# Attention matmuls padded to the full 128x128 form, output blocks turned in pairs

## The chip, the cores and the metric

The kernel runs on one core of one Trainium2 chip. The metric is the device time of one execution in microseconds (us). Before the change three runs gave a median of 2785.61 us (2781.79 to 2786.69).

## The reference, cut to what matters

The program is a whole perceiver layer; the change touches its cross-attention. With 16 batches of 64 tokens, 16 heads and 1601 context rows of 64 channels:

```python
kv_rope = kv_c * cos[None] + _rotate_half(kv_c) * sin[None]
q_r = jnp.einsum('bshq,hqr->bhsr', q_big, W_qr)
k_r = jnp.einsum('bld,hdr->bhlr', kv_rope, W_kr)
scores = jnp.einsum('bhsr,bhlr->bhsl', q_r, k_r)
attn = jax.nn.softmax(scores, axis=-1)
ctx_c = jnp.einsum('bhsl,bld->bhsd', attn, kv_rope)
```

After it come a gated delta-rule attention, a SwiGLU stage and a quantised feed-forward stage, which the change leaves alone.

## The kernel before

A fold stage turns the query weights and the key weights into one query of 64 channels per head, so that scores are query times rotated context row. It leaves the queries split in a high part (partitions 0 to 63 of `q_split`) and a low part (64 to 127). `attention_phase` then goes over the 16 batches. All engines run their own instruction lists and meet at semaphores; the order on each engine is written by hand. Batch 0 is written out, batches 1 to 12 are a loop of two batches a turn, the last three are written out again.

A batch (`main`) works on 13 tiles of 128 context rows, the last of 65 (`LAST`). Its 13 slots are software-pipelined:

- Scores (L662, L663, `scores`): in two halves of 512 query columns, a 128-row matmul of the doubled keys `k_hi` with the split queries, then a 72-row matmul of `k_lo` (64 rows) and eight rows that subtract each query's maximum. ScalarE takes the exponential (L766) into `probs`.
- The rest of each probability that bf16 loses is subtracted on VectorE or GpSimd into `probs_lo` (L827, L588), half the tiles each.
- Sums (L678, L679, L688): probabilities as stationary operand times the values, 65 or 64 columns, 24 matmuls a tile.

Into these slots `plan` weaves work for the neighbouring batches, called units, which share two PSUM banks `ps_r` in turn; a unit may not start on TensorE before VectorE has released the bank two units back (`r_used`):

- "turn" (L623, L627): four units that transpose the next batch's keys, in slots 0 and 1; the 65-row tile is followed by a transpose of 8 rows, to fill the padded width.
- "fin" (L642): two units in slot 2 that transpose the last batch's outputs, four 64-channel blocks of 128 queries each; ScalarE copies the high part (L741), VectorE subtracts the low one (L808).
- "max" (L632): 32 units in slots 2 to 10 that compute next-batch scores in rough form, 64 rows times 402 columns, whose maximum over the columns VectorE takes (L798). Four stand in slot 2, 28 in slots 3 to 10. In a slot of four, two stand directly behind the two score halves and two behind the sums; in a slot of three the last place is left out.
- "row" (L636): one unit in slot 11 that turns the eight columns of maxima into eight rows; VectorE spreads them into `q_max` (L805).

After the last tile VectorE scales the sums (L830, L832). SyncE loads the context two batches ahead (L516, L517) and copies the queries for the max units (L523). `attention_out_phase` (L858, L859) multiplies the result by the output weights.

Of the kernel before, what the change touches and what calls it, by code (L numbers as in the profile page):

```python
# [14 lines left out]
P = 128  # L15
# [406 lines left out]
def attention_phase(nc, ctx_in, cos_in, sin_in, ident, q_split):  # L422
# [9 lines left out]
    with ExitStack() as ctx:  # L432
# [5 lines left out]
        v_hi = m.sb("a_v_hi", [P, 2, KT, XC + 1], BF16)  # L438
        v_lo = m.sb("a_v_lo", [P, 2, KT, XC], BF16)
        k_hi = m.sb("a_k_hi", [P, 2, KT * P], F32R)  # L440
        k_lo = m.sb("a_k_lo", [XC + 8, 2, KT * P], F32R)
        q_max = m.sb("a_q_max", [XC + 8, 2, XH * T], F32R)
        probs = m.sb("a_probs", [P, 2, XH * T])
        probs_lo = m.sb("a_probs_lo", [P, 3, XH * T], BF16)
        chunk_max, row_max = m.sb("a_chunk_max", [P, 8, 4]), m.sb("a_row_max", [P, 8])
        minus_sel = m.sb("a_minus_sel", [P, 8])
        recip, outs = m.sb("a_recip", [P, 8]), m.sb("a_outs", [P, 8, XC])
        ps_r = [m.ps(f"a_ps_r{r}", [P, 512]) for r in range(2)]
# [6 lines left out]
                 "c_hi_ready").split()  # L455
        s = {k: m.sem("a_" + k) for k in names}
        block = ctx.enter_context(nc.Block())
        PREP, FIN = 4 + 32 + 1, 2
        POOL_TILES = [0, 2, 4, 6, 8, 10]
        DVE_TILES = [k for k in range(KT) if k not in POOL_TILES]  # L460

# [43 lines left out]
        @block.sync  # L505
        def _(sp):
            full = (KT - 1) * P
            sp.wait_ge(s["setup"], 5)
            for dst, src in ((cosines, cos_in), (sines, sin_in)):
                sp.dma_start(dst[:, 0:KT - 1, :], src[0:full, :].rearrange("(j p) d -> p j d", p=P)).then_inc(s["tables_loaded"], 16)  # L510
                sp.dma_start(dst[0:LAST, KT - 1, :], src[full:L, :]).then_inc(s["tables_loaded"], 16)

            def load_kv(n):
                sp.wait_ge(s["rope_step"], n * 3)
                seq = ctx_in[bass.ds(n, 1)].rearrange("b l d -> (b l) d")
                sp.dma_start(kv[:, 0:KT - 1, :], seq[0:full, :].rearrange("(j p) d -> p j d", p=P)).then_inc(s["kv_loaded"], 16)  # L516
# [12 lines left out]

            def main(n, p, tile, before, after, after2):  # L530
                if after2:
                    load_kv(n + 2)
                if after:
                    load_q(n + 1, 1 - p, tile + p, before)

            over_batches(sp, main, prep0, lambda: None)

        @block.gpsimd
        def _(pool):
# [2 lines left out]
            nc.gpsimd.memset(sines[:, KT - 1, :], 0.0).then_inc(s["setup"], 1)  # L542
            nc.gpsimd.memset(minus_sel[:], 0.0).then_inc(s["setup"], 1)
            nc.gpsimd.memset(v_hi[:, :, :, XC:XC + 1], 1.0).then_inc(s["setup"], 1)
            pool.wait_ge(s["setup"], 5)

            nc.gpsimd.affine_select(out=minus_sel[:], in_=minus_sel[:], compare_op=ALU.not_equal, fill=-1.0, base=-XC,
                                    pattern=[[-1, 8]], channel_multiplier=1).then_inc(s["sel_ready"], 1)
            pool.wait_ge(s["tables_loaded"], 64)
            half = XC // 2  # L550

            def rope_products(n, first):
                pool.wait_ge(s["kv_loaded"], n * 32 + 32)
                if not first:
                    pool.wait_ge(s["vals_ready"], n * 2)
                nc.gpsimd.tensor_tensor(by_cos[:], kv[:], cosines[:], ALU.mult).then_inc(s["rope_step"], 1)
                nc.gpsimd.tensor_tensor(by_sin[:, :, 0:half], kv[:, :, half:XC], sines[:, :, 0:half], ALU.mult).then_inc(s["rope_step"], 1)
                nc.gpsimd.tensor_tensor(by_sin[:, :, half:XC], kv[:, :, 0:half], sines[:, :, half:XC], ALU.mult).then_inc(s["rope_step"], 1)
# [53 lines left out]
        def _(pe):  # L612
            def r_use(what, u, first, p, served, served_tile):

                kind, j, _ = what
                bank = ps_r[u % 2]
                pe.wait_ge(s["r_used"], first + max(u - 1, 0))
                if kind == "turn":
                    if j == 0:
                        pe.wait_ge(s["keys_ready"], served + 1)  # L620
                    for k in range(4 * j, min(4 * j + 4, KT)):
                        o = (k % 4) * P
                        last = nc.tensor.transpose(bank[:, o:o + width(k)], keys2[0:width(k), k].rearrange("p a d -> p (a d)"),  # L623
                                                   ident[0:width(k), 0:width(k)])
                        if k == KT - 1:

                            last = nc.tensor.transpose(bank[:, o + LAST:o + LAST + 8], keys2[0:8, k].rearrange("p a d -> p (a d)"), ident[0:8, 0:8])  # L627
                elif kind == "max":
                    rows, c = j // 4, j % 4
                    if j == 0:  # L630
                        pe.wait_ge(s[f"q_loaded{p}"], served_tile * 16 + 16)
                    last = nc.tensor.matmul(bank[:, 0:MC], q_max[0:XC, p, rows * P:(rows + 1) * P], k_hi[0:XC, p, c * MC:(c + 1) * MC],  # L632
                                            start=True, stop=True)
                elif kind == "row":
                    pe.wait_ge(s["max_ready"], served + 1)
                    last = nc.tensor.matmul(bank[XC:XC + 8, 0:P], row_max[:], ident[:], start=True, stop=True)  # L636
                else:
                    if j == 0:
                        pe.wait_ge(s["outs_ready"], served + 1)
# [90 lines left out]
        def _(act):  # L730
            def hi_copy(what, u, first, p, served, served_tile):

                kind, j, _ = what
                bank = ps_r[u % 2]
                act.wait_ge(s["r_filled"], first + (u + 1))
                if kind == "turn":
                    o = j * 512
                    n_cols = min(512, LPAD - o)
                    nc.scalar.activation(k_hi[:, p, o:o + n_cols], bank[:, 0:n_cols], ACT.Copy).then_inc(s["k_hi_ready"], 1)
                else:  # L740
                    nc.scalar.activation(q_of(slice(0, XC), served_tile, p, slice(8 * j, 8 * j + 8)),  # L741
                                         bank[0:XC, :].rearrange("p (h t) -> p h t", t=T), ACT.Copy).then_inc(s["c_hi_ready"], 1)
# [38 lines left out]
        @block.vector  # L781
        def _(dve):
            for p in range(2):
                last = nc.vector.memset(k_lo[XC:XC + 8, p, :].bitcast(F32), 1.0)
            last.then_inc(s["ones_ready"], 1)

            def r_use(what, u, first, p, served, served_tile):
                kind, j, _ = what
# [8 lines left out]
                elif kind == "max":  # L797
                    nc.vector.tensor_reduce(chunk_max[:, j // 4, j % 4:j % 4 + 1], bank[:, 0:MC], AX_X, ALU.max).then_inc(s["r_used"], 1)  # L798
                    if j == 31:
                        dve.wait_ge(s["r_used"], first + (u + 1))  # L800
                        nc.vector.tensor_reduce(row_max[:], chunk_max[:], AX_X, ALU.max).then_inc(s["max_ready"], 1)
                elif kind == "row":
                    rows = bank[XC:XC + 8, 0:P].unsqueeze(1).to_broadcast([8, 8, P])
                    sel = minus_sel[XC:XC + 8, :].unsqueeze(2).to_broadcast([8, 8, P])
                    nc.vector.tensor_tensor(q_max[XC:XC + 8, p, :].rearrange("p (j q) -> p j q", q=P), rows, sel, ALU.mult).then_inc(s["r_used"], 1)  # L805
                else:
                    dve.wait_ge(s["c_hi_ready"], served * 2 + (j + 1))
                    nc.vector.tensor_tensor(q_of(slice(XC, P), served_tile, p, slice(8 * j, 8 * j + 8)),  # L808
                                            bank[0:XC, :].rearrange("p (h t) -> p h t", t=T),
                                            q_of(slice(0, XC), served_tile, p, slice(8 * j, 8 * j + 8)), ALU.subtract).then_inc(s["r_used"], 1)  # L810

            def prep0():
                dve.wait_ge(s["sel_ready"], 1)
                dve.wait_ge(s["ones_ready"], 1)
                for u in range(PREP):
                    what = ("turn", u, u) if u < 4 else ("max", u - 4, u) if u < 36 else ("row", 0, u)
                    r_use(what, u, 0, 0, 0, 0)
# [1422 lines left out]
```

## Time and profile before

| | before |
|---|---|
| median of the runs shown | 2785.61 us |
| span of the profiled execution, first to last instruction | 2783.3 us |
| TensorE busy, mean granted clock | 2275.0 us (82%), 0.705 |
| VectorE busy | 1320.1 us (47%) |
| ScalarE busy | 879.4 us (32%) |
| GpSimd busy | 713.0 us (26%) |

PE is TensorE's matmul row, PEld its weight load, DVE VectorE, ACT ScalarE, POOL GpSimd, SP SyncE. A granted clock of 1.00 is 2.4 GHz and one of 0.50 is 1.2 GHz. A matmul's record goes from its start to the end of its output, and records overlap, so the cost of one in a row of many is read from start to start.

### The profile page before, as it was taken

Reading aid. Unit: us, or ns where it says so; the run is one execution under the profiler, and the core shown is the slowest. Engines: PE = TensorE matmul, PEld = TensorE weight load, DVE = VectorE, ACT = ScalarE, POOL = GpSimd, SP = SyncE. Lnnn points to the kernel's source line nnn. Section 1 sums busy time; section 2 is a strip of 40 time slices with the busy share of each in tenths; the row PEclk is TensorE's granted clock in tenths of the full one; section 3 lists DMA queues with packets and bytes.
Section 4 is the critical chain, followed back from the end, with each engine's and each line's share of the span. In section 5 each row is a group of like instructions: output and inputs, shape, how many; then the busy total and the mean of one; then the engine's idle time right before and its main releaser. Section 6 shows DMA issues by size and latency. Waiting matters only on the chain. (4 is left out here: it accounts for less than half of the span.)

```text
span 2783.3 us, 48329 instructions
## 1 busy us (share of the span) xinstructions
PE 2275.0 (82%) x18595; PEld 1668.8 (60%) x18596; DVE 1320.1 (47%) x1947; ACT 879.4 (32%) x1096; POOL 713.0 (26%) x890
## 2 busy tenths in 40 slices
PE   4859999999999999999637888888888888887564
PEld 3535555555555555565426777777777777777552
DVE  3336544444444444430233555555555555554457
ACT  2223222222222222220132444444444444443325
POOL 0024323233323233210033333333323333322000
PEclk7568656656565655565566888888888888888676
DMA  1120000000000000000001111111111111110010
GB/s 55 53 50 11 11 11 16 11 11 11 10 11 11 11 11 5 4 1 0 2 17 24 24 23 23 23 23 23 23 23 23 23 23 23 23 18 13 32 40 16
DMA packets 210473, 52.96 MB, mean 19 GB/s; under 512 B 184060, under 2 KB 207420, under 8 KB 210364
## 3 DMA queue, kind: packets, MB, share of 16 engines
q1 hardware_dynamic: 210364, 51.33, 8.8%
q8 instruction: 90, 1.47, 0.2%
q14 instruction: 19, 0.16, 0.0%
HBM read 39.75 MB, written 7.34 MB: 17 GB/s over the span
## 5 line engine op out<-in xcount | busy, mean ns | idle before, releaser
L798 DVE TENSOR_REDUCE a_chunk_max<-a_ps_r 128x1 f32<-128x402 f32 x512 | 285.8, 574 | 375.4 <-PE a_ps_r L632 374.5
L766 ACT ACTIVATE a_probs<-a_ps_s 128x1024 f32<-128x1024 f32 (+1 forms) x208 | 212.9, 1023 | 717.9 <-PE a_ps_s L663 717.9
L1598 DVE SCALAR_TENSOR_TENSOR d_conv<-d_pj,d_taps,d_conv 128x496 f32<-128x496 f32 (+5 forms) x384 | 279.4, 732 | 267.1 <-ACT d_conv L1461 258.1
L588 POOL TENSOR_TENSOR a_probs_lo<-a_probs 128x1024 bf16<-128x1024 f32 x96 | 181.7, 1892 | 679.4 <-ACT a_probs L766 671.5
L632 PE MATMUL a_ps_r<-a_k_hi,a_q_max 64*128 64x402 f32 x512 | 310.2, 636 | 28.8 <-DVE q_split L808 20.5
L662 PE MATMUL a_ps_s<-q_split,a_k_hi 128*128 (+2 forms) x416 | 277.4, 667 | 1.3 <-DVE a_q_max L805 1.3
L632 PEld LDWEIGHTS a_ps_r<-a_k_hi,a_q_max 64*128 64x128 f32 x512 | 132.3, 272 | 211.8 <-DVE a_chunk_max L798 164.2
L663 PE MATMUL a_ps_s<-a_q_max,a_k_lo 72*128 72x512 f32 (+1 forms) x416 | 225.5, 542 | 0.7 <-issue 0.7
L1461 ACT ACTIVATE d_conv<-d_pj,d_taps 128x512 f32<-128x512 f32 (+1 forms) x128 | 87.1, 680 | 308.3 <-PE d_pj L1251 308.2
L678 PE MATMUL a_ps_acc<-a_v_hi,a_probs 128*128 128x65 bf16 (+1 forms) x1664 | 178.0, 224 | 0.1
L679 PE MATMUL a_ps_acc<-a_v_lo,a_probs 128*128 128x64 bf16 (+1 forms) x1664 | 177.9, 224 | 0.0
L662 PEld LDWEIGHTS a_ps_s<-q_split,a_k_hi 128*128 128x128 f32 (+1 forms) x416 | 104.1, 250 | 103.1 <-issue 98.2
L827 DVE TENSOR_TENSOR a_probs_lo<-a_probs 128x1024 bf16<-128x1024 f32 (+1 forms) x112 | 136.8, 1221 | 45.9 <-ACT a_probs L766 45.9
L678 PEld LDWEIGHTS a_ps_acc<-a_v_hi,a_probs 128*128 128x128 bf16 (+1 forms) x1664 | 157.0, 120 | 0.5 <-issue 0.5
L679 PEld LDWEIGHTS a_ps_acc<-a_v_lo,a_probs 128*128 128x128 bf16 (+1 forms) x1664 | 156.0, 119 | 0.2
L1179 POOL TENSOR_TENSOR d_decay_m<-d_decay,d_mult 128x1024 f32<-128x1024 f32 x16 | 30.4, 1900 | 418.9 <-DVE d_mult L1616 418.9
L688 PEld LDWEIGHTS a_ps_acc<-a_v_hi,a_probs_lo 128*128 128x128 bf16 (+1 forms) x1664 | 84.7, 117 | 62.1 <-issue 59.4
L663 PEld LDWEIGHTS a_ps_s<-a_q_max,a_k_lo 72*128 72x128 f32 (+1 forms) x416 | 115.0, 277 | 6.9 <-issue 4.3
L1294 PE MATMUL d_r<-ident,d_vs 96*128 96x96 f32 x256 | 39.3, 317 | 93.6 <-DVE d_vn L1639 70.1
L688 PE MATMUL a_ps_acc<-a_v_hi,a_probs_lo 128*128 128x65 bf16 (+1 forms) x1664 | 113.7, 225 | 0.6 <-DVE a_probs_lo L827 0.6
L1260 PE MATMUL d_r<-d_head_sel,d_sq 128*128 128x2 f32 x256 | 72.7, 353 | 32.6 <-ACT d_yb L1488 25.0
L1294 PEld LDWEIGHTS d_r<-ident,d_vs 96*128 96x128 f32 x256 | 31.7, 184 | 100.6 <-DVE d_vn L1639 73.2
(358 smaller groups left out, 4839.0 us busy)
## 6 DMA issues: line engine op xcount, KB each, us to landing
a_kv<-in_ctx_dram SPq DMA_DIRECT2D x16, 384.0 KB
a_q_max<-q_split SPq DMA_DIRECT2D x16, 256.0 KB, 3.3
inv_back<-d_inv_both SPq DMA_DIRECT2D x16, 256.0 KB, 2.0
d_x_both<-inv_back SPq DMA_DIRECT2D x128, 32.0 KB, 2.4
d_raw_v<-in_L_attn_Wv_dram SPq DMA_DIRECT2D x16, 192.0 KB, 2.5
d_raw_g<-in_L_attn_Wg_dram SPq DMA_DIRECT2D x16, 192.0 KB, 2.5
d_raw_o<-in_L_attn_Wo_dram SPq DMA_DIRECT2D x16, 192.0 KB, 2.5
f_wq<-in_L_xattn_Wq_dram SPq DMA_DIRECT2D x8, 256.0 KB
```

The lines of the kernel that those rows point to most:

```text
L588: nc.gpsimd.tensor_tensor(probs_lo[0:w, k % 3, :], probs[0:w, (k + p) % 2, :], upper[0:w, (k + p) % 2, :], ALU.subtract).then_inc(s["lo_po ...
L632: last = nc.tensor.matmul(bank[:, 0:MC], q_max[0:XC, p, rows * P:(rows + 1) * P], k_hi[0:XC, p, c * MC:(c + 1) * MC], start=True, stop=True)
L662: nc.tensor.matmul(out, k_hi[:, p, k * P:k * P + w], q, start=True, stop=False)
L663: last = nc.tensor.matmul(out, k_lo[:, p, k * P:k * P + w], q_max[:, p, half * 512:(half + 1) * 512], start=False, stop=True)
L678: nc.tensor.matmul(out, weights, v_hi[0:w, p, k, :], start=(k == 0 and j % 4 == 0), stop=False, skip_group_check=True)
L679: nc.tensor.matmul(out[:, 0:XC], weights, v_lo[0:w, p, k, :], start=False, stop=False, skip_group_check=True)
L688: last = nc.tensor.matmul(acc[:, j // 4, j % 4], probs_lo[0:w, k % 3, j * P:(j + 1) * P], v_hi[0:w, p, k, :], start=False, stop=(k == KT - ...
L766: nc.scalar.activation(probs[0:width(k), (k + p) % 2, :], ps_s[(k + p) % 2][0:width(k), :], ACT.Exp).then_inc(s["exp_done"], 1)
L798: nc.vector.tensor_reduce(chunk_max[:, j // 4, j % 4:j % 4 + 1], bank[:, 0:MC], AX_X, ALU.max).then_inc(s["r_used"], 1)
L827: nc.vector.tensor_tensor(probs_lo[0:w, k % 3, :], probs[0:w, (k + p) % 2, :], upper[0:w, (k + p) % 2, :], ALU.subtract).then_inc(s["lo_dv ...
L1461: nc.scalar.activation(conv[t % 2][0:rows, toks], PJ[0:rows, toks], ACT.Copy, scale=taps[0:rows, t, TAPS - 1:TAPS]).then_inc(s["tap3"], 1)
L1598: ins = nc.vector.scalar_tensor_tensor(out=dst, in0=src[:, :, 0:T - d], scalar=taps[0:rows, t, TAPS - 1 - d:TAPS - d], in1=dst, op0=ALU.mu ...
```

## The change

The max matmul reads 96 rows instead of 64: rows 64 to 95 of `q_max` are set to zero once, and the doubled keys stand there in `k_hi`. The eight maximum rows move from partitions 64 to 71 to 96 to 103, so that the second score matmul has 104 rows instead of 72. The row unit's stationary operand has 128 columns, of which 120 are zero, instead of 8. The last key tile is filled up to 72 rows by loading the last seven context rows again, with a small DMA for each table and each batch, so that the extra 8-row transpose goes. There is one fin unit instead of two: four transposes that each turn two 64-channel blocks at once, with two copies and two subtractions on one bank.

```diff
-        PREP, FIN = 4 + 32 + 1, 2
+        PREP, FIN = 4 + 32 + 1, 1
-            sp.wait_ge(s["setup"], 5)
+            sp.wait_ge(s["setup"], 7)
...
+                sp.dma_start(dst[LAST:LAST + REPEAT, KT - 1, :], src[L - REPEAT:L, :]).then_inc(s["tables_loaded"], 16)
...
+                sp.dma_start(kv[LAST:LAST + REPEAT, KT - 1, :], seq[L - REPEAT:L, :]).then_inc(s["kv_loaded"], 16)
...
+            nc.gpsimd.memset(row_max[:], 0.0).then_inc(s["setup"], 1)
+            pool.wait_ge(s["setup"], 6)
+            nc.gpsimd.memset(q_max[XC:MROW, :, :].bitcast(F32), 0.0).then_inc(s["setup"], 1)
+            pool.wait_ge(s["setup"], 7)
...
-                    last = nc.tensor.matmul(bank[:, 0:MC], q_max[0:XC, p, rows * P:(rows + 1) * P], k_hi[0:XC, p, c * MC:(c + 1) * MC],
+                    last = nc.tensor.matmul(bank[:, 0:MC], q_max[0:MROW, p, rows * P:(rows + 1) * P], k_hi[0:MROW, p, c * MC:(c + 1) * MC],
...
-                    last = nc.tensor.matmul(bank[XC:XC + 8, 0:P], row_max[:], ident[:], start=True, stop=True)
+                    last = nc.tensor.matmul(bank[:, 0:P], row_max[:], ident[:], start=True, stop=True)
...
-                        last = nc.tensor.transpose(bank[0:XC, k * P:(k + 1) * P], outs[:, 4 * j + k, :], ident[:])
+                        last = nc.tensor.transpose(bank[:, k * P:(k + 1) * P], outs[:, 2 * k:2 * k + 2, :].rearrange("p o d -> p (o d)"), ident[:])
...
+                    for odd in range(2):
+                        nc.scalar.activation(blocks_of(slice(0, XC), served_tile, p, odd),
+                                             bank[odd * XC:(odd + 1) * XC, :].rearrange("p (i h t) -> p i h t", h=2, t=T), ACT.Copy).then_inc(s["c_hi_ready"], 1)
```

On TensorE, slot 2 of the loop's first batch, from its first score half to the first sums, stood so before (names are output<-inputs, sizes those of the output):

```order
L662 MATMUL a_ps_s<-q_split,a_k_hi 128x512
L663 MATMUL a_ps_s<-a_q_max,a_k_lo 128x512
L617 REGISTER_ALU
L642 MATMUL a_ps_r<-ident,a_outs 64x128 x4
L662 MATMUL a_ps_s<-q_split,a_k_hi 128x512
L663 MATMUL a_ps_s<-a_q_max,a_k_lo 128x512
L617 REGISTER_ALU
L642 MATMUL a_ps_r<-ident,a_outs 64x128 x4
L685 ISA
L688 MATMUL a_ps_acc<-a_v_hi,a_probs_lo 128x65 x8
```

and with the change the same place stands so:

```order
L670 MATMUL a_ps_s<-q_split,a_k_hi 128x512
L671 MATMUL a_ps_s<-a_q_max,a_k_lo 128x512
L629 REGISTER_ALU
L650 MATMUL a_ps_r<-ident,a_outs 128x128 x4
L670 MATMUL a_ps_s<-q_split,a_k_hi 128x512
L671 MATMUL a_ps_s<-a_q_max,a_k_lo 128x512
L629 REGISTER_ALU
L639 ISA
L640 MATMUL a_ps_r<-a_k_hi,a_q_max 128x402
L693 ISA
L696 MATMUL a_ps_acc<-a_v_hi,a_probs_lo 128x65 x8
```

The first max matmul has moved up into the place of the second fin unit; three instead of four are left behind the sums of this slot. In all later slots the order of the matmuls is as before.

## Rows read from the trace of the kernel before

**Rows 1.** The page, 40 slices: TensorE's granted clock in tenths.
```profile
PEclk7568656656565655565566888888888888888676
```

**Rows 2.** Windows, batch 0 and batches 1 to 14: busy time, clock, DMA, GB/s.
```profile
226.60:270.70 44.10, 43.19 (x417) 27.73 (x418) 29.07 (x45) 16.71 (x19) 23.36 (x12) 0.94 0.05 11
270.70:1190.00 919.30, 870.99 (x5790) 525.49 (x5790) 437.15 (x683) 231.53 (x277) 295.78 (x164) 0.61 0.05 10
```

**Rows 3.** Timeline of DVE: batch ends 0 and 14 (start, us, [idle <-releaser]).
```profile
270.72 0.21 DVE L830 RECIPROCAL a_recip<-a_ps_acc 128x8 f32<-128x8 f32 x1 [0.51 <-PE a_ps_acc L688]
...
1197.09 0.21 DVE L830 RECIPROCAL a_recip<-a_ps_acc 128x8 f32<-128x8 f32 x1 [0.51 <-PE a_ps_acc L688]
```

**Rows 4.** Windows of batch 0 (first two) and batch 1; PE PEld DVE ACT POOL.
```profile
237.10:266.80 29.70, 29.38 (x284) 17.30 (x283) 22.22 (x36) 9.54 (x10) 16.24 (x9) 1.00 0.07 15
266.80:270.70 3.90, 3.90 (x71) 2.99 (x68) 2.46 (x3) 2.41 (x3) 0.00 (x0) 1.00 0.00 0
270.70:281.20 10.50, 8.52 (x74) 5.91 (x74) 7.15 (x12) 4.83 (x9) 10.14 (x5) 0.91 0.13 27
281.20:330.50 49.30, 49.30 (x264) 27.73 (x264) 21.92 (x35) 8.97 (x9) 11.82 (x8) 0.50 0.04 9
330.50:336.60 6.10, 6.10 (x90) 4.71 (x88) 2.54 (x4) 3.00 (x3) 0.00 (x0) 0.72 0.01 3
```

**Rows 5.** Timeline of PE, then PEld, in batch 6, clock 0.50.
```profile
638.34 0.70 PE L632 MATMUL a_ps_r<-a_k_hi,a_q_max 64*128 64x402 f32 x1
638.97 0.79 PE L662 MATMUL a_ps_s<-q_split,a_k_hi 128*128 x1
639.56 0.63 PE L663 MATMUL a_ps_s<-a_q_max,a_k_lo 72*128 72x512 f32 x1
640.12 0.70 PE L632 MATMUL a_ps_r<-a_k_hi,a_q_max 64*128 64x402 f32 x1
...
639.13 0.33 PEld L663 LDWEIGHTS a_ps_s<-a_q_max,a_k_lo 72*128 72x128 f32 x1
640.12 0.28 PEld L632 LDWEIGHTS a_ps_r<-a_k_hi,a_q_max 64*128 64x128 f32 x1 [0.65 <-DVE a_chunk_max L798]
```

**Rows 6.** Timeline of PE in batch 0, clock 1.00.
```profile
237.08 0.50 PE L662 MATMUL a_ps_s<-q_split,a_k_hi 128*128 128x512 f32 x1
...
237.74 0.44 PE L632 MATMUL a_ps_r<-a_k_hi,a_q_max 64*128 64x402 f32 x1
238.11 0.50 PE L662 MATMUL a_ps_s<-q_split,a_k_hi 128*128 128x512 f32 x1
```

**Rows 7.** Timeline of PE: score matmuls in a row, clock 0.50, then 1.00.
```profile
227.64 0.63 PE L662 MATMUL a_ps_s<-q_split,a_k_hi 128*128 128x512 f32 x1
228.07 0.63 PE L663 MATMUL a_ps_s<-a_q_max,a_k_lo 72*128 72x512 f32 x1
...
269.03 0.40 PE L662 MATMUL a_ps_s<-q_split,a_k_hi 128*128 128x512 f32 x1
269.26 0.40 PE L663 MATMUL a_ps_s<-a_q_max,a_k_lo 72*128 72x512 f32 x1
```

**Rows 8.** Timeline of DVE and PE: the wait in slot 2 of batch 1.
```profile
277.91 1.28 DVE L808 TENSOR_TENSOR q_split<-a_ps_r,q_split 64x512 f32 x2 [1.75 <-ACT q_split L741]
278.74 2.58 PE L632 MATMUL a_ps_r<-a_k_hi,a_q_max 64*128 64x402 f32 x4 [1.48 <-DVE q_split L808]
```

**Rows 9.** Windows at the start of batch 0.
```profile
226.00:228.00 2.00, 1.38 (x3) 1.16 (x4) 0.57 (x1) 0.00 (x0) 0.00 (x0) 0.50 0.00 0
...
232.00:234.00 2.00, 1.72 (x24) 1.18 (x21) 0.46 (x1) 1.56 (x3) 1.92 (x2) 1.00 0.04 8
```

**Rows 10.** Timelines of POOL and SP at the start of the attention.
```profile
180.53 0.15 POOL L540 MEMSET a_kv<- 128x64 f32 x1 [178.97 <-POOLq L52]
189.82 1.93 POOL L556 TENSOR_TENSOR a_by_cos<-a_kv,a_cos 128x832 f32<-128x832 f32 x1 [8.45 <-DMA a_kv<-in_ctx_dram]
...
182.72 1.40 SPq L511 DMA_DIRECT2D a_sin<-in_sin_dram  x1
```

More of the change, by code:

```diff
@@ L27 @@
 LPAD = 4 * MC
+REPEAT = LPAD - L
+MROW = 96
 class Pools:
@@ L440, in attention_phase @@
         k_hi = m.sb("a_k_hi", [P, 2, KT * P], F32R)
-        k_lo = m.sb("a_k_lo", [XC + 8, 2, KT * P], F32R)
-        q_max = m.sb("a_q_max", [XC + 8, 2, XH * T], F32R)
+        k_lo = m.sb("a_k_lo", [MROW + 8, 2, KT * P], F32R)
+        q_max = m.sb("a_q_max", [MROW + 8, 2, XH * T], F32R)
         probs = m.sb("a_probs", [P, 2, XH * T])
         probs_lo = m.sb("a_probs_lo", [P, 3, XH * T], BF16)
-        chunk_max, row_max = m.sb("a_chunk_max", [P, 8, 4]), m.sb("a_row_max", [P, 8])
+        chunk_max, row_max = m.sb("a_chunk_max", [P, 8, 4]), m.sb("a_row_max", [P, P])
         minus_sel = m.sb("a_minus_sel", [P, 8])
@@ L472, in q_of, with blocks_of @@
             return q_split[parts, bass.ds(tile, 1), heads, p * T:(p + 1) * T].rearrange("p n h t -> p (n h) t")
+        def blocks_of(parts, tile, p, odd):
+            heads = q_split[parts, bass.ds(tile, 1), :, p * T:(p + 1) * T].rearrange("p n h t -> p (n h) t")
+            return heads.rearrange("p (i o h) t -> p i o h t", o=2, h=2)[:, :, odd]
         def width(k):
@@ L544, in _ @@
             nc.gpsimd.memset(v_hi[:, :, :, XC:XC + 1], 1.0).then_inc(s["setup"], 1)
-            pool.wait_ge(s["setup"], 5)
-            nc.gpsimd.affine_select(out=minus_sel[:], in_=minus_sel[:], compare_op=ALU.not_equal, fill=-1.0, base=-XC,
+            nc.gpsimd.memset(row_max[:], 0.0).then_inc(s["setup"], 1)
+            pool.wait_ge(s["setup"], 6)
+            nc.gpsimd.memset(q_max[XC:MROW, :, :].bitcast(F32), 0.0).then_inc(s["setup"], 1)
+            pool.wait_ge(s["setup"], 7)
+            nc.gpsimd.affine_select(out=minus_sel[:], in_=minus_sel[:], compare_op=ALU.not_equal, fill=-1.0, base=-MROW,
                                     pattern=[[-1, 8]], channel_multiplier=1).then_inc(s["sel_ready"], 1)
-            pool.wait_ge(s["tables_loaded"], 64)
+            pool.wait_ge(s["tables_loaded"], 96)
             half = XC // 2
             def rope_products(n, first):
-                pool.wait_ge(s["kv_loaded"], n * 32 + 32)
+                pool.wait_ge(s["kv_loaded"], n * 48 + 48)
                 if not first:
@@ L621, in r_use @@
                     for k in range(4 * j, min(4 * j + 4, KT)):
[L622 to L627, printed above, removed]
+                        o, w = (k % 4) * P, P if k < KT - 1 else LAST + REPEAT
+                        last = nc.tensor.transpose(bank[:, o:o + w], keys2[0:w, k].rearrange("p a d -> p (a d)"), ident[0:w, 0:w])
                 elif kind == "max":
@@ L740, in hi_copy @@
                 else:
-                    nc.scalar.activation(q_of(slice(0, XC), served_tile, p, slice(8 * j, 8 * j + 8)),
-                                         bank[0:XC, :].rearrange("p (h t) -> p h t", t=T), ACT.Copy).then_inc(s["c_hi_ready"], 1)
+                    for odd in range(2):
+                        nc.scalar.activation(blocks_of(slice(0, XC), served_tile, p, odd),
+                                             bank[odd * XC:(odd + 1) * XC, :].rearrange("p (i h t) -> p i h t", h=2, t=T), ACT.Copy).then_inc(s["c_hi_ready"], 1)
             def keys_twice(n):
@@ L783, in _ @@
             for p in range(2):
-                last = nc.vector.memset(k_lo[XC:XC + 8, p, :].bitcast(F32), 1.0)
-            last.then_inc(s["ones_ready"], 1)
+                nc.vector.memset(k_lo[XC:MROW, p, :].bitcast(F32), 0.0).then_inc(s["ones_ready"], 1)
+                nc.vector.memset(k_lo[MROW:MROW + 8, p, :].bitcast(F32), 1.0).then_inc(s["ones_ready"], 1)
             def r_use(what, u, first, p, served, served_tile):
@@ L800, in r_use @@
                         dve.wait_ge(s["r_used"], first + (u + 1))
-                        nc.vector.tensor_reduce(row_max[:], chunk_max[:], AX_X, ALU.max).then_inc(s["max_ready"], 1)
+                        nc.vector.tensor_reduce(row_max[:, MROW:MROW + 8], chunk_max[:], AX_X, ALU.max).then_inc(s["max_ready"], 1)
                 elif kind == "row":
-                    rows = bank[XC:XC + 8, 0:P].unsqueeze(1).to_broadcast([8, 8, P])
-                    sel = minus_sel[XC:XC + 8, :].unsqueeze(2).to_broadcast([8, 8, P])
-                    nc.vector.tensor_tensor(q_max[XC:XC + 8, p, :].rearrange("p (j q) -> p j q", q=P), rows, sel, ALU.mult).then_inc(s["r_used"], 1)
-                else:
[L807 to L810, printed above, removed]
+                    rows = bank[MROW:MROW + 8, 0:P].unsqueeze(1).to_broadcast([8, 8, P])
+                    sel = minus_sel[MROW:MROW + 8, :].unsqueeze(2).to_broadcast([8, 8, P])
+                    nc.vector.tensor_tensor(q_max[MROW:MROW + 8, p, :].rearrange("p (j q) -> p j q", q=P), rows, sel, ALU.mult).then_inc(s["r_used"], 1)
+                else:
+                    for odd in range(2):
+                        dve.wait_ge(s["c_hi_ready"], served * 2 + (odd + 1))
+                        last = nc.vector.tensor_tensor(blocks_of(slice(XC, P), served_tile, p, odd),
+                                                       bank[odd * XC:(odd + 1) * XC, :].rearrange("p (i h t) -> p i h t", h=2, t=T),
+                                                       blocks_of(slice(0, XC), served_tile, p, odd), ALU.subtract)
+                    last.then_inc(s["r_used"], 1)
             def prep0():
                 dve.wait_ge(s["sel_ready"], 1)
-                dve.wait_ge(s["ones_ready"], 1)
+                dve.wait_ge(s["ones_ready"], 4)
                 for u in range(PREP):
```

## The prediction

> **What bounds the kernel now.** I read the page's slices first. The granted clock stands at five to six tenths through the first half of the span and at eight tenths in the later stages [rows 1]. The windows by stage come next: in batches 1 to 14 TensorE is busy 871.0 of 919.3 us and VectorE 437.2, at a clock of 0.61, while batch 0, which does the same work but for the fin units, ran at 0.94 [rows 2]. The timeline of VectorE dates the ends of batches 0 and 14: 926.4 us for 14 batches, 66.2 each [rows 3]. Batch 0 needed 44.1 [rows 2].
>
> The windows of batches 0 and 1 show where that difference lies [rows 4]. I call the part from the start of slot 3 to the row unit the stretch; it holds 28 of the 32 max units. In batch 0 it took 29.7 us at a clock of 1.00 throughout, in batch 1 49.3 us at 0.50 throughout. TensorE was busy for all of it in batch 1, VectorE for 21.9 us. So TensorE bounds the stretch, and at the lower of its two levels, 1.2 GHz.
>
> The timeline of one piece shows that even at this level it isn't all streaming [rows 5]. Max, score, score, and the next max starts 1.78 us after the first. The weight load of the second score matmul (72 rows) begins at 639.13, while the matmul ahead still runs, to 639.56. The load of the max matmul (64 rows) begins at 640.12, at the same moment as its matmul's record, and the first score matmul's load after it is just as exposed. Between score matmuls alone the pitch is 0.43 us at 0.50 and 0.23 at 1.00, whether of 128 or of 72 rows [rows 7]. So a trio without exposed loads would be 0.43 + 0.43 + 0.34 = 1.20 us (0.34 is 0.43 x 402/512, an estimate): 0.58 us of each 1.78 go into changing from 64 rows to more and back. At full clock the trio in batch 0 took 238.11 - 237.08 = 1.03 us [rows 6], and without the changes it would take 0.23 + 0.23 + 0.20 = 0.66 (0.20: between 0.18 by columns and the 0.23 of a score matmul): 0.37 us each.
>
> **The change part by part.**
>
> *The max matmul of 96 rows.* The trace has no 96-row matmul here. The nearest is the 72-row one, which is loaded ahead and lets the next be loaded ahead [rows 5, 7]; the other end is the 64-row one with all its exposure. From below a max costs 0.18 us at full clock, from above the 0.37 it has now (237.74 to 238.11 [rows 6]). I take the 72-row behaviour and 0.20, since 96 lies between two forms, 72 and 128, that show it. In each slot of the stretch two max units stand directly behind score halves, so 16 trios a batch. The others stand behind the sums, and I count nothing for them.
>
> *The stretch at full clock.* TensorE alone: 29.7 - 16 x 0.37 = 23.8 us. VectorE's own work in that stretch is 22.2 us [rows 4]. The two engines hand two banks back and forth and now need almost the same, so neither is clearly late; the next limit is VectorE. Bounds are 22.2 (VectorE, never waiting) and 29.7 (nothing gained). I take 24.0, next to the larger of the two sums, because VectorE has 1.6 us of slack to lose there.
>
> *The clock.* That it can be held is shown by batch 0, where the stretch, with exposed loads, stayed at 1.00. In batches 1 to 14 it falls in slot 2, where TensorE waits 1.48 us for the fin units [rows 8], and then stays at 0.50 to the end of the stretch although TensorE's record is busy without a gap; it rises again only behind the max units (0.72 in the last window of batch 1 [rows 4]). What ran before other rises is dense score and sum work: at the start of batch 0 the window from 226 still has 0.50 and that from 232 has 1.00 [rows 9]. With the exposed loads gone, the stretch becomes such work. I therefore let the clock fall in slot 2 as now, since that wait stays, and rise after about 5 us. In these 5 us the work runs at 24.0/40.0 of its speed (40.0 is the stretch at 0.50 without exposed loads, 49.3 - 16 x 0.58), which loses 5 x (1 - 24.0/40.0) = 2.0 us. Bounds: 0 if it doesn't fall, 40.0 - 24.0 = 16 if it never rises. The stretch is 26.0 us in batches 1 to 14, and 24.0 in batch 0.
>
> *The slots behind the stretch.* They took 6.1 us in batch 1 and 3.9 in batch 0 [rows 4], the same matmuls at 0.72 and 1.00. If the clock is already up, 2.2 us go in each batch.
>
> *The fin unit.* Eight transposes become four, so that the first max unit moves up in front of the sums. But the second needs the bank of the fin unit, which VectorE now releases only after both subtracts, where before the first one sufficed. TensorE's wait of 1.48 us [rows 8] becomes about 0.64 longer (half of the 1.28 us pair), and one max unit less stands behind it. Queued behind that waiting matmul are two more max units and slot 3's scores, and ScalarE's exponential waits for those. Gain and loss cancel; between -1 and +1 us a batch, I take 0.
>
> *The start.* SyncE's loads now wait for two more memsets on GpSimd, of which the one of 2 x 1024 columns counts. The 64-column memset is recorded at 0.15 us [rows 10]; by columns 32 of these would be 4.8 us, and one instruction's fixed part alone 0.15. I take 2.5. Two small table loads are then issued ahead of the context, and one behind it, at up to 1.40 us each [rows 10], partly under the transfers for which GpSimd's first product waits 8.45 us already [rows 10]: 1.5 us. Together 4 us, bounds 0 to 9. Later small loads go two batches ahead of their use and cost nothing; if that cover failed, it would be some 1.4 us a batch.
>
> *The sum.* Stretch, batches 1 to 14: 14 x (49.3 - 26.0) = 326. Slots behind it: 14 x 2.2 = 31. Batch 0: 29.7 - 24.0 = 6. Start: 4 lost. Together 359 us less than the profiled execution's 2783.3: 2424. The median of the runs lies 2.3 us above that span, so 2427 us.
>
> **The rivals.**
>
> *The clock swings.* With both engines near 23 us, TensorE will wait for a released bank several times a slot, for some tenths of a microsecond each, and the clock might drop and return instead of staying. The stretch would lie half-way between 24.0 and 40.0, at 32.0: 14 x 17.3 = 242, half of the 31 behind it, 6 less, 4 lost: 2526 us. For it speaks the fall in slot 2 after a single wait of 1.48 us; against it that batch 0, whose VectorE is busy 22.2 of 29.7 us on the same two banks, kept 1.00. The Trainium skill, "TensorE: Matmul & The Clock Gate", section "A second HAM failure mode: psum-queue depth-cycling", tells of a kernel that cycled through PSUM banks and whose short idle times between matmul groups made the clock go to and fro between its two levels; by that rule this rival would be the likely outcome. Batch 0's window at 1.00 doesn't agree with it, at the waits that were there.
>
> *The clock stays low.* The loads are hidden but the stretch remains at 0.50: 40.0 instead of 49.3, 14 x 9.3 = 130, batch 0's 6, and 4 lost: 2654 us. For it speaks that TensorE's record is already without gaps at 0.50 and the clock didn't rise; against it rows 9.
>
> *The change doesn't do what it says.* If 96 rows, like 64, expose the load, nothing is gained but the start is paid: 2790 us. Against it stands the 72-row matmul.
>
> *Slower: the single fin bank.* Place: slot 2 of batches 1 to 14 and the last fin unit. If two copies and two subtracts run one after the other in front of one release, TensorE's 1.48 us wait grows by a whole pair of 1.28 us and ScalarE's second copy, about 2 us, 15 times: 30 us. It decides only if the exposed loads stay; then 2786 + 30 + 4 = 2820 us.
>
> **How the numbers follow.** My forecast, 2427 us, has a chance of 0.70; its own range is 2370 to 2480 (the stretch between 22.2 with no fall of the clock, and 29). The swinging clock has 0.13, the low clock 0.09, no effect 0.04, slower 0.04. The range of 2370 to 2560 takes in the forecast and the swinging clock and leaves out the others. Differences under 0.2%, some 5.6 us, can't be told from none. The first three cases are faster: 0.92. The case without effect is 4 us slower, within that bound: 0.04. Slower: 0.04.
>
> **What would show it.** In the trace after, the load of the max matmul starts before its matmul's neighbour ends, and a trio's pitch at full clock is near 0.66 us. The window of the stretch in batch 1 reads some 26 us with VectorE busy for over 80% of it, and a clock near 0.9; batch ends come about 41 us apart. The start of batch 0's first score matmul is about 4 us later than now. The forecast is wrong if the stretch still shows 0.50 (low clock), values between (swinging), or if the load of the max matmul starts with it as in rows 5.

## The result and the profile after

The changed kernel takes 2450.89 us (median of four runs, 2449.43 to 2452.63), against 2786.15 for the kernel before, run beside it: a ratio of 0.879, with a 95% interval of 0.878 to 0.881. The forecast was 2427. The profiled execution has a span of 2448.8 us at a mean granted clock of 0.802, where [rows 1] belonged to 2783.3 us at 0.705.

The page's slices and the two costliest groups of max work, and behind them the first of these groups in the kernel before (output<-input, shapes, count | busy us, mean ns | idle before, and what ended most of it):

```profile
PEclk9665999999899975557788788878878887787776
...
L807 DVE TENSOR_REDUCE a_chunk_max<-a_ps_r 128x1 f32<-128x402 f32 x512 | 280.9, 573 | 67.2 <-PE a_ps_r L640 55.7
L640 PE MATMUL a_ps_r<-a_k_hi,a_q_max 96*128 96x402 f32 x512 | 207.7, 432 | 57.0 <-DVE q_split L818 32.1
...
L798 DVE TENSOR_REDUCE a_chunk_max<-a_ps_r 128x1 f32<-128x402 f32 x512 | 285.8, 574 | 375.4 <-PE a_ps_r L632 374.5
```

The fives and sixes of [rows 1] have become eights and nines in slices 5 to 14; in slice 15 the attention ends and its output stage follows. One maximum costs VectorE as much as before (573 ns and 574), but its waits for TensorE have gone from 374.5 us in all to 55.7.

The windows of batch 0 (first two) and batch 1, answering [rows 4], with the columns of [rows 4] and then the clock. The first is the stretch of batch 0, the fourth that of batch 1, from slot 3 to the row unit; the fifth and sixth are the two parts of the fourth:

```profile
243.30:270.00 26.70, 23.41 (x284) 17.89 (x284) 23.45 (x36) 9.76 (x10) 17.14 (x10) 1.00 0.08 17
270.00:273.70 3.70, 3.70 (x65) 2.84 (x64) 2.45 (x2) 2.20 (x3) 0.00 (x0) 1.00 0.00 0
273.70:284.00 10.30, 7.08 (x69) 5.23 (x70) 7.12 (x12) 4.91 (x9) 9.95 (x5) 0.98 0.13 27
284.00:310.30 26.30, 24.69 (x284) 18.90 (x284) 21.59 (x36) 9.65 (x10) 12.06 (x8) 0.94 0.07 17
284.00:287.00 3.00, 3.00 (x19) 2.27 (x19) 1.59 (x4) 0.64 (x1) 2.55 (x3) 0.51 0.00 0
287.00:310.30 23.30, 21.69 (x270) 16.63 (x268) 20.00 (x33) 9.01 (x10) 9.51 (x5) 1.00 0.08 19
310.30:314.20 3.90, 3.90 (x66) 2.97 (x65) 2.52 (x4) 2.41 (x3) 0.00 (x0) 1.00 0.02 4
```

In batch 1 the stretch fell from 49.3 to 26.3 us, what follows it from 6.1 to 3.9, and slots 0 to 2 stayed (10.5 to 10.3). Batch 0 at full clock with exposed loads needed 29.7 us for the stretch [rows 4]. So of the 23.0 us that batch 1 gained there, 49.3 - 29.7 = 19.6 go with the clock, and 3.4 are left for the loads' own time. Batch 0, at 1.00 before and after, agrees: its stretch fell from 29.7 to 26.7 us.

The timelines of PE, then PEld, in batch 7 at clock 1.00, answering [rows 5] and [rows 6]:

```profile
547.10 0.40 PE L670 MATMUL a_ps_s<-q_split,a_k_hi 128*128 x1
547.34 0.40 PE L671 MATMUL a_ps_s<-a_q_max,a_k_lo 104*128 104x512 f32 x1
547.58 0.35 PE L640 MATMUL a_ps_r<-a_k_hi,a_q_max 96*128 96x402 f32 x1
547.76 0.40 PE L670 MATMUL a_ps_s<-q_split,a_k_hi 128*128 x1
...
547.34 0.19 PEld L640 LDWEIGHTS a_ps_r<-a_k_hi,a_q_max 96*128 96x128 f32 x1
547.58 0.19 PEld L670 LDWEIGHTS a_ps_s<-q_split,a_k_hi 128*128 128x128 f32 x1
```

The load of the max matmul starts at 547.34, 0.24 us before its matmul; in [rows 5] both started together. The trio, the two score matmuls of a half and a max, now takes 547.76 - 547.10 = 0.66 us.

The whole span, by stretches: from the start of the attention's setup (180.53 before, 184.84 after) to the spread of the first maxima 2.0 us more; batch 0 from there to its end 3.3 less; batches 1 to 14 take 591.8 (865.52 - 273.71) instead of 926.4, 334.6 less; the rest 2.9 less. The stage ahead of the attention, which the change leaves alone, ended 4.3 us later in this execution. Sum: -334.5.

### The profile page after: what moved, and what is told of

It reads as the page before. It is cut to its first block and busy times, and to the rows that moved or that the text cites. A ratio compares the mean times of both kernels' runs of the same rounds, so it can differ in the third digit from the quotient of the medians.

```text
span 2448.8 us, 48160 instructions
## 1 busy us (share of the span) xinstructions
PE 1900.2 (78%) x18516; PEld 1525.9 (62%) x18516; DVE 1322.7 (54%) x1949; ACT 881.6 (36%) x1096; POOL 715.3 (29%) x892
## 5 line engine op out<-in xcount | busy, mean ns | idle before, releaser
L807 DVE TENSOR_REDUCE a_chunk_max<-a_ps_r 128x1 f32<-128x402 f32 x512 | 280.9, 573 | 67.2 <-PE a_ps_r L640 55.7
L640 PE MATMUL a_ps_r<-a_k_hi,a_q_max 96*128 96x402 f32 x512 | 207.7, 432 | 57.0 <-DVE q_split L818 32.1
L670 PE MATMUL a_ps_s<-q_split,a_k_hi 128*128 (+2 forms) x416 | 181.9, 437 | 1.3 <-DVE a_q_max L814 1.3
L640 PEld LDWEIGHTS a_ps_r<-a_k_hi,a_q_max 96*128 96x128 f32 x512 | 101.5, 208 | 120.0 <-DVE a_chunk_max L807 73.6
L671 PE MATMUL a_ps_s<-a_q_max,a_k_lo 104*128 104x512 f32 (+1 forms) x416 | 173.8, 418 | 0.0
L686 PE MATMUL a_ps_acc<-a_v_hi,a_probs 128*128 128x65 bf16 (+1 forms) x1664 | 131.8, 196 | 0.1
L687 PE MATMUL a_ps_acc<-a_v_lo,a_probs 128*128 128x64 bf16 (+1 forms) x1664 | 131.2, 196 | 0.0
L686 PEld LDWEIGHTS a_ps_acc<-a_v_hi,a_probs 128*128 128x128 bf16 (+1 forms) x1664 | 112.8, 100 | 0.6 <-issue 0.5
L687 PEld LDWEIGHTS a_ps_acc<-a_v_lo,a_probs 128*128 128x128 bf16 (+1 forms) x1664 | 111.8, 100 | 0.4
L1271 PE MATMUL d_r<-d_head_sel,d_sq 128*128 128x2 f32 x256 | 72.7, 353 | 32.7 <-ACT d_yb L1499 25.1
L1271 PEld LDWEIGHTS d_r<-d_head_sel,d_sq 128*128 128x128 f32 x256 | 69.2, 330 | 34.8 <-ACT d_yb L1499 26.8
L696 PE MATMUL a_ps_acc<-a_v_hi,a_probs_lo 128*128 128x65 bf16 (+1 forms) x1664 | 90.0, 198 | 0.6 <-DVE a_probs_lo L838 0.6
```

Of the source, the lines that this page charges most:

```text
L640: last = nc.tensor.matmul(bank[:, 0:MC], q_max[0:MROW, p, rows * P:(rows + 1) * P], k_hi[0:MROW, p, c * MC:(c + 1) * MC], start=True, stop ...
L670: nc.tensor.matmul(out, k_hi[:, p, k * P:k * P + w], q, start=True, stop=False)
L671: last = nc.tensor.matmul(out, k_lo[:, p, k * P:k * P + w], q_max[:, p, half * 512:(half + 1) * 512], start=False, stop=True)
L686: nc.tensor.matmul(out, weights, v_hi[0:w, p, k, :], start=(k == 0 and j % 4 == 0), stop=False, skip_group_check=True)
L687: nc.tensor.matmul(out[:, 0:XC], weights, v_lo[0:w, p, k, :], start=False, stop=False, skip_group_check=True)
L696: last = nc.tensor.matmul(acc[:, j // 4, j % 4], probs_lo[0:w, k % 3, j * P:(j + 1) * P], v_hi[0:w, p, k, :], start=False, stop=(k == KT - ...
```

## The experiments

Runs are compared with the kernel before, run beside them (2791.16 us in the first set, 2791.01 in the second, 2795.38 in the third). The theory was that the 64-row max matmuls between matmuls of more rows expose weight loads, and that these keep the clock at 0.50. Its rivals were the other parts of the change, the number of rows by itself, and the streaming of columns in the 64-row form.

**The max matmul alone.** The kernel before, with only this and what places the zero rows, so that the second score matmul has 104 rows here too:

```diff
-                    last = nc.tensor.matmul(bank[:, 0:MC], q_max[0:XC, p, rows * P:(rows + 1) * P], k_hi[0:XC, p, c * MC:(c + 1) * MC],
+                    last = nc.tensor.matmul(bank[:, 0:MC], q_max[0:MROW, p, rows * P:(rows + 1) * P], k_hi[0:MROW, p, c * MC:(c + 1) * MC],
```

> The kernel before with one part of the change alone: the max matmul reads 96 rows (zeros in rows 64 to 95). Two fin units, the 8-column row unit and the 8-row transpose stay as before. Theory A (each change between a 64-row matmul and a larger one exposes a weight load, and these idle pieces also keep the clock at 0.50): all of the gain comes back, 2450 us give or take 15, stretch of batch 1 near 26 us. Theory C (the narrow forms of the fin, row and turn units are what costs time and brings the clock down): at least half of the gain is missing, over 2610 us.

Measured: 2444.05 us, ratio 0.875 (0.871 to 0.878): the whole gain. It lies 7 us below the changed kernel, whose ratio, 0.878 to 0.881, was measured in another set and touches this one. VectorE's group of batch ends (count: duration ns min/median/max, first and last start) in this kernel, and the same group in the changed one:

```profile
L833 DVE RECIPROCAL a_recip<-a_ps_acc x16: 207/208/209, 270.7 to 882.3; 128x8 f32<-128x8 f32 x16
```
```profile
L841 DVE RECIPROCAL a_recip<-a_ps_acc x16: 207/208/209, 273.7 to 889.0; 128x8 f32<-128x8 f32 x16
```

Fifteen batches took 611.6 us here and 615.3 with the full change, so the other parts together cost about 3.7 us in the batches. Of the 8.1 us between the two profiled spans (2440.7 and 2448.8), 2.2 lie ahead of the attention, where the kernels are the same (its setup starts at 182.65 and at 184.84).

**Everything but the max matmul, and 65 rows.** The changed kernel, with 64 rows in the max matmul again, and then with 65:

```diff
-                    last = nc.tensor.matmul(bank[:, 0:MC], q_max[0:MROW, p, rows * P:(rows + 1) * P], k_hi[0:MROW, p, c * MC:(c + 1) * MC],
+                    last = nc.tensor.matmul(bank[:, 0:MC], q_max[0:XC, p, rows * P:(rows + 1) * P], k_hi[0:XC, p, c * MC:(c + 1) * MC],
...
+                    last = nc.tensor.matmul(bank[:, 0:MC], q_max[0:XC + 1, p, rows * P:(rows + 1) * P], k_hi[0:XC + 1, p, c * MC:(c + 1) * MC],
```

> The changed kernel with the max matmul put back to 64 rows; all other parts of the change stay. Theory A: the gain is gone, 2780 to 2800 us (the start and the single fin bank are paid), stretch of batch 1 again 49 us at 0.50. Theory C: under 2700 us.

> The changed kernel with 65 rows in the max matmul (one zero row) instead of 96. Theory A (the exposed load comes with the 64-row form, and 65 rows no longer have it): as the changed kernel, 2451 us give or take 8, stretch at a clock over 0.9. Theory B (it is the number of rows in use that holds the clock down, the loads only add to it): loads hidden, but the stretch still at 0.50 for most of its length, 2600 to 2660 us.

Measured: 2786.30 us with 64 rows, ratio 0.999 (0.996 to 1.001); 2450.49 with 65, ratio 0.878 (0.874 to 0.882). One row more is worth 336 us, and 31 rows beyond that nothing: it is a matter of form, and the boundary lies between 64 and 65 rows. The full 128 rows that the title speaks of are not needed here.

**A tiny matmul behind each max, of 64 rows and of 96.** The changed kernel, with 16 columns in unused places of the bank:

```diff
+                    last = nc.tensor.matmul(bank[:, MC:MC + 16], q_max[0:XC, p, rows * P:(rows + 1) * P], k_hi[0:XC, p, c * MC:c * MC + 16],
+                                            start=True, stop=True)
```

> The changed kernel, with a matmul of 64 rows and only 16 columns behind every 96-row max matmul (into 16 unused columns of the same bank; nothing reads them). It brings back the two changes of form per max unit, almost without any streaming in the 64-row form. Theory A (the weight loads exposed at the change between 64 rows and more keep the clock low): the stretch returns to about 0.50 and some 49 us or more, the time to 2700-2850 us. Theory B (it is the streaming of 402 columns in the 64-row form that keeps the clock low, the exposed loads cost only their own time): the clock of batches 1 to 14 stays above 0.9 and the exposed loads add 16 x 0.37 us in each of 15 batches, 89 us: 2500-2570 us.

> The control of the run before: the same 16-column matmul behind every max matmul, but of 96 rows, so that no form changes. Both theories: one more weight load and 16 columns for each of 32 max units a batch, hidden partly behind VectorE, 0.05 to 0.15 us each: 15 x 32 x 0.05 to 0.15 = 24 to 72 us at most, 2450-2520 us, clock as in the changed kernel (0.94 in batches 1 to 15).

Measured: 2846.61 us with 64 rows (the middle one of three runs; a fourth took 5855 us for a reason that isn't known, and is left out), ratio 1.016 (1.013 to 1.020); 2465.23 with 96 rows, ratio 0.881 (0.879 to 0.883). The window of batches 1 to 15, and PE and PEld in one piece at clock 0.50, with 64 rows:

```profile
288.60:1291.00 1002.40, 946.92 (x6622) 671.36 (x6622) 463.91 (x697) 249.68 (x294) 307.35 (x170) 0.62 0.04 10
...
318.44 0.70 PE L640 MATMUL a_ps_r<-a_k_hi,a_q_max 96*128 96x402 f32 x1
319.07 0.38 PE L642 MATMUL a_ps_r<-a_k_hi,a_q_max 64*128 64x16 f32 x1
319.38 0.79 PE L672 MATMUL a_ps_s<-q_split,a_k_hi 128*128 x1
...
319.07 0.28 PEld L642 LDWEIGHTS a_ps_r<-a_k_hi,a_q_max 64*128 64x128 f32 x1 [0.34 <-issue]
319.38 0.29 PEld L672 LDWEIGHTS a_ps_s<-q_split,a_k_hi 128*128 128x128 f32 x1
```

and with 96 rows, the piece at clock 1.00:

```profile
269.90:905.10 635.20, 561.79 (x6622) 473.68 (x6622) 448.23 (x697) 249.42 (x294) 307.56 (x170) 0.93 0.07 15
...
318.90 0.35 PE L640 MATMUL a_ps_r<-a_k_hi,a_q_max 96*128 96x402 f32 x1
319.09 0.17 PE L642 MATMUL a_ps_r<-a_k_hi,a_q_max 96*128 96x16 f32 x1
...
318.90 0.19 PEld L642 LDWEIGHTS a_ps_r<-a_k_hi,a_q_max 96*128 96x128 f32 x1
```

The instructions are as many in both (x6622). With 64 rows the load starts with its matmul, and so does the next; with 96 it starts 0.19 us ahead. The fifteen batches take 1002.4 us at 0.62 in the one and 635.2 at 0.93 in the other. The change of form with hardly any streaming keeps the clock low, as the theory had it; the streaming theory's 2500 to 2570 us is refuted. But it didn't bring the clock down: in batch 0 of the same 64-row kernel the stretch, with a tiny matmul behind every max, stayed at 1.00:

```profile
252.60:282.10 29.50, 29.50 (x281) 20.91 (x281) 20.46 (x33) 8.99 (x9) 13.22 (x9) 1.00 0.07 15
```

In batch 1 the clock falls in slot 2, behind TensorE's wait, in the 64-row kernel as in the changed one; with 96 rows alone it is back 3 us into the stretch.

**The max units of a slot behind its sums.** In slots 2 to 10, in the kernel before (64 rows) and in the changed one (96). Three groups of max matmuls in a slot of four become one, so that the form changes a third as often there:

```diff
-                        if k >= 2:
-                            neighbour()
...
-                        neighbour()
+                        if k < 2:
+                            neighbour()
```

> The kernel before (64-row max matmuls) with one thing moved: in slots 2 to 10 all max units of a slot stand together behind the sums, so that TensorE changes between 64 rows and more twice a slot instead of six times. The computation is the same. Theory A (exposed loads, and the idle array in them, hold the clock): with a third of the changes the clock comes back in the stretch and the time lies near the same grouping with 96 rows (next run), within 60 us. Theory B (the number of rows in use holds the clock down): the stretch stays at 0.50; a slot takes 1.7 us of scores, 1.3 of sums and 3.5 max at 0.5, 4.9 instead of 6.1 us, so 2650 to 2700 us.

> The changed kernel (96-row max matmuls) with the same grouping: all max units of a slot behind the sums. Both theories: no load is exposed and the clock is up; but the third and fourth unit of a slot wait for VectorE to release a bank with nothing else to do in between, so it is slower than the changed kernel: a slot of 0.9 + 0.7 + 4 x 0.5 = 3.6 us against 3.1, 2480 to 2530 us.

Measured: 2629.32 us with 64 rows, ratio 0.943 (0.940 to 0.946); 2500.45 with 96, ratio 0.896 (0.893 to 0.899). The second is as expected, the first lies 129 us above it and fits neither theory's number cleanly. Six windows of 2 us in batch 1, with 64 rows; its row unit, behind all max units, starts at 320.00:

```profile
300.00:302.00 2.00, 2.00 (x12) 1.29 (x12) 0.36 (x1) 0.14 (x1) 0.00 (x0) 0.50 0.00 0
...
306.00:308.00 2.00, 1.69 (x28) 1.08 (x26) 1.47 (x2) 1.50 (x2) 0.40 (x1) 1.00 0.04 8
...
312.00:314.00 2.00, 1.98 (x20) 1.42 (x21) 1.98 (x3) 0.28 (x1) 0.00 (x0) 0.94 0.00 0
314.00:316.00 2.00, 1.70 (x16) 1.07 (x13) 0.82 (x3) 0.74 (x1) 1.18 (x1) 0.50 0.00 0
...
318.00:320.00 2.00, 2.00 (x26) 1.38 (x25) 0.00 (x0) 1.03 (x1) 0.00 (x0) 0.50 0.00 0
...
322.00:324.00 2.00, 2.00 (x42) 1.64 (x38) 2.00 (x2) 1.26 (x2) 0.00 (x0) 1.00 0.00 0
```

The clock swings within the stretch: low, up, and down again for some 6 us, until the max units end. With fewer changes of form it is no longer held down and not yet held up, which is the prediction's rival of the swinging clock, in another kernel. With 96 rows the order costs 50 us against the changed kernel (2450.89), but not by the clock. One window over batches 1 to 15, and a wait in it:

```profile
277.00:938.90 661.90, 551.35 (x6174) 403.67 (x6173) 445.84 (x698) 251.40 (x293) 308.36 (x170) 0.93 0.07 15
...
292.42 0.45 PE L640 MATMUL a_ps_r<-a_k_hi,a_q_max 96*128 96x402 f32 x1 [0.48 <-DVE a_chunk_max L806]
```

TensorE waits about half a microsecond for a bank once a slot, and the clock stays at 0.93. In all these waits come to 62.9 us here and to 59.0 with 64 rows, so that they alone don't make the clock swing.

**Half the columns for VectorE.** The changed kernel, the maximum taken over 201 columns of 402:

```diff
-                    nc.vector.tensor_reduce(chunk_max[:, j // 4, j % 4:j % 4 + 1], bank[:, 0:MC], AX_X, ALU.max).then_inc(s["r_used"], 1)
+                    nc.vector.tensor_reduce(chunk_max[:, j // 4, j % 4:j % 4 + 1], bank[:, 0:MC // 2], AX_X, ALU.max).then_inc(s["r_used"], 1)
```

> The changed kernel, but VectorE takes the maximum over 201 of the 402 columns of a bank; half of the columns are left out of the rough maximum, so the result is computed with another shift. It asks what limits the stretch now. If VectorE and the two banks do (26.3 us in batch 1 with VectorE busy for over 80%): its work falls by about 28 x 0.2 = 5.6 us a batch, the stretch to about 22, 2390 to 2410 us. If TensorE does: 2445 to 2451.

Measured: 2411.64 us, ratio 0.865 (0.862 to 0.867), just above the 2390 to 2410 expected if VectorE is the limit. The stretch of batch 1:

```profile
271.20:295.70 24.50, 23.60 (x284) 18.95 (x284) 16.21 (x35) 9.64 (x10) 12.43 (x8) 0.93 0.08 18
```

It is 1.8 us shorter than in the changed kernel, though VectorE has 5.4 us less to do: TensorE, busy 23.6 of 24.5 us, is the limit then. So VectorE and the two banks hold the stretch of the changed kernel up by no more than that. Over the fifteen batches the time is 586.7 us instead of 615.3.

**The output stage in the same form.** Here 64 and 128 rows alternate matmul by matmul. The changed kernel, with the low weights filled up to 128 rows by zeros:

```diff
-                    last = nc.tensor.matmul(sums[n % 2][:], ctx_split[0:XC, n, h, :], out_lo[:, h, :], start=False, stop=(h == XH - 1))
+                    last = nc.tensor.matmul(sums[n % 2][:], ctx_split[:, n, h, :], out_lo[:, h, :], start=False, stop=(h == XH - 1))
...
+            nc.gpsimd.memset(out_lo[XC:P, :, :].bitcast(F32), 0.0)
```

> The changed kernel, and in the output stage behind the attention, where 128-row and 64-row matmuls alternate at a pitch of 0.51 us and a clock of 0.50 (256 of them, 131 us), the 64-row ones get 128 rows too (zeros in rows 64 to 127 of the low part of the weights, set in the fold stage on the idle GpSimd). Theory A: loads go under the matmul ahead and the clock rises; the pitch comes to that of a load at full clock, 0.19 to 0.23 us, and the stage to 50 to 60 us: 2370 to 2380 us. If the loads are hidden but the clock stays at 0.50, the pitch is that of a load there, 0.29 to 0.33: 2395 to 2405. If padding doesn't help here: 2451.

Measured: 2353.39 us, ratio 0.842 (0.838 to 0.845), below the 2370 to 2380 expected. The stage's window and its matmuls in the changed kernel without this edit:

```profile
895.00:1025.00 130.00, 129.45 (x254) 72.48 (x254) 3.37 (x8) 0.00 (x0) 0.00 (x0) 0.50 0.00 0
...
930.03 0.58 PE L870 MATMUL o_sum<-out_lo,q_split 64*128 64x256 f32 x1
930.54 0.58 PE L869 MATMUL o_sum<-out_hi,q_split 128*128 128x256 f32 x1
```

and with it:

```profile
895.00:925.00 30.00, 29.39 (x242) 29.19 (x240) 3.37 (x8) 0.00 (x0) 0.00 (x0) 0.99 0.00 1
...
894.23 0.41 PE L873 MATMUL o_sum<-out_hi,q_split 128*128 128x256 f32 x1
894.44 0.41 PE L874 MATMUL o_sum<-out_lo,q_split 128*128 128x256 f32 x1
...
898.91 0.28 PE L874 MATMUL o_sum<-out_lo,q_split 128*128 128x256 f32 x1
899.03 0.28 PE L873 MATMUL o_sum<-out_hi,q_split 128*128 128x256 f32 x1
...
898.80 0.19 PEld L874 LDWEIGHTS o_sum<-out_lo,q_split 128*128 128x128 f32 x1
898.92 0.19 PEld L873 LDWEIGHTS o_sum<-out_hi,q_split 128*128 128x128 f32 x1
```

The pitch falls from 0.51 us to 0.21 still at the low clock, and to 0.12 once the clock is up: the same two steps as in the attention, in a place without VectorE's banks.

**The two together.** The kernel before, with the max matmul and the output stage padded, and nothing else of the change; its diff is that of the first and of the last experiment.

> The parts that paid, together: the kernel before with the max matmul alone at 96 rows (two fin units, as before) and the output stage's 64-row matmuls at 128 rows. If the single fin bank and the small loads of the full change cost the 7 us by which the max alone was ahead, and the output stage gives its 97 us: 2444 - 97 = 2347 us, give or take 4. If the 7 us were chance: 2353.

Measured: 2349.61 us, ratio 0.841 (0.839 to 0.843). It has the lowest median of all, but its runs (2344.37 to 2350.27) touch those of the run before it (2350.21 to 2353.72), so that the 4 us between them are not shown, and neither is what the smaller parts cost.

## Why the prediction was right, and where its sizes were off

- *What bounds the kernel, and the 96-row form.* Confirmed. The trio came out at the predicted 0.66 us, and the 72-row row was the right neighbour to go by; a max matmul of 65 rows gives the same time.
- *The clock.* It falls in slot 2, rises with the exposed loads gone and stays, as forecast, but after 3 us of the stretch instead of about 5. That the loads are the cause was argued from rows of one kernel; the pair of tiny matmuls shows that the change of form, loads and all, does it, in the sense that a clock once fallen doesn't return within the stretch; batch 0 held 1.00 with it. What brings the clock down in slot 2 was not tried. Whether the exposure of the load or some other side of the change counts can't be told apart, since each change of form here had an exposed load.
- *The stretch and the slots behind it.* Batch 1 came out as worked out: 23.0 us (forecast 23.3) and 2.2 us (forecast 2.2). In the stretch this is partly luck, since two errors cancel. The 3.0 us at the low clock are worth 1.8 at the full one, by the prediction's 24.0/40.0, so the fall costs an estimated 1.2 us instead of 2.0, and the stretch at full clock is 23.3 + 1.8 = 25.1 instead of 24.0. The sum of 14 batches did not come out: 334.6 us against 326 + 31 = 357. The step that was mis-sized is taking batch 1 for all 14: it was longer than its successor before (65.8 us to 64.7) but hardly after (40.5 to 40.3); the average gain is 334.6 / 14 = 23.9. Before the change, VectorE's timeline dates the ends of batches 1 and 2 so (that of batch 0 is in [rows 3]):

```profile
336.55 0.21 DVE L830 RECIPROCAL a_recip<-a_ps_acc 128x8 f32<-128x8 f32 x1 [0.63 <-PE a_ps_acc L688]
401.28 0.21 DVE L830 RECIPROCAL a_recip<-a_ps_acc 128x8 f32<-128x8 f32 x1 [0.76 <-PE a_ps_acc L688]
```

- *Batch ends 41 us apart.* 591.8 / 14 = 42.3 on average. A batch that opens a turn of the loop takes some 5 us more than the other (45.3 and 40.3 in the second turn). Its first transposes wait with no releaser in the profile, before as after, so that nothing was gained there:

```profile
404.91 1.37 PE L623 MATMUL a_ps_r<-ident,a_keys 128*128 128x128 f32 x8 [3.66 <-issue]
```
```profile
357.94 1.36 PE L635 MATMUL a_ps_r<-ident,a_keys 128*128 128x128 f32 x8 [3.53 <-issue]
```

- *Batch 0, 6 us.* 3.3 from the spread of the maxima on, of which 3.0 in the stretch. At full clock the forecast of 24.0 us for it was too low: it took 26.7. VectorE is busy 23.45 us of it, 1.9 more than in batch 1, and TensorE 23.41, so that neither fills it. A part of the difference is one subtraction on VectorE that took 2.47 us instead of 1.22, behind which TensorE waited 1.50:

```profile
252.77 2.47 DVE L838 TENSOR_TENSOR a_probs_lo<-a_probs 128x1024 bf16<-128x1024 f32 x1
...
255.78 0.45 PE L640 MATMUL a_ps_r<-a_k_hi,a_q_max 96*128 96x402 f32 x1 [1.50 <-DVE a_chunk_max L807]
```

  Why that subtraction took longer was not tried.
- *The fin unit, 0.* TensorE's wait did grow, as the prediction's half-pair had it, from 1.48 us [rows 8] to 2.33 in batch 1, and from 20.5 to 32.1 in all:

```profile
280.94 1.39 DVE L818 TENSOR_TENSOR q_split<-a_ps_r,q_split 64x512 f32 x2 [1.79 <-ACT q_split L750]
282.38 0.45 PE L640 MATMUL a_ps_r<-a_k_hi,a_q_max 96*128 96x402 f32 x1 [2.33 <-DVE q_split L818]
```

  The rest of the change beside the max costs 3.7 us in 15 batches, by the first experiment: 0.2 a batch, within -1 to +1. The rival that it decides the sign (+30 us) is refuted: all but the max is within measurement of no change.
- *The start, 4 us.* 2.0, of which the larger memset took 1.80; the added loads cost next to nothing.
- *The rivals.* "Stays low" (2654 us) and "no effect" (2790) are refuted. "Swings" (2526) did not come here: TensorE waits for released banks as foretold, but little (count and longest wait behind the sum):

```profile
PE a_ps_r L640 <- DVE a_chunk_max L807: 21.4, 86, 1.5
```

  The clock of the stretch reads 0.94. The Trainium skill, "TensorE: Matmul & The Clock Gate", section "A second HAM failure mode: psum-queue depth-cycling", tells of a kernel whose clock swung with frequent short idle times between its matmul groups, which made this rival look likely; here the 96-row order with a wait of half a microsecond in each slot held 0.93 too, and only the same order with 64 rows swung.

## What to carry over

Where matmuls of 64 contraction rows stand between larger ones, look at whether the weight load's record starts with its matmul; if so, fill the small ones with zero rows (one row more was enough here), first where they alternate most closely. A TensorE record without a gap at the lower clock is no proof that only work fills it. Price such a change by the neighbour's pitch at both clocks, then average over all kinds of turn of a loop, not one batch.

## What was not expected of the hardware

One row decides: 64 rows gave 2786.30 us and 65 gave 2450.49. A 64-row matmul of 16 columns, 32 in a batch, costs (1002.4 - 635.2) / 14 = 26.2 us a batch against the same in 96 rows (the last of the fifteen batches has none). The pitch of 0.12 us in the padded output stage is shorter than the 0.19 us that a weight load of this type shows in its own record at full clock, so the records of these loads overlap one another; the expectation took the load for the limit and came out too slow.
